# Leaving out the unread products in front of the first group norm and behind the output projection

## The chip, the cores and the metric

The kernel runs on one core of one Trainium2 chip, as a single launch. Its time is the device time of that core in microseconds (us). Three timed runs of the kernel before gave 948.5, 948.72 and 945.65 us, with a median of 948.5. A further run was taken with the profiler; it took 947.5 us.

## What is computed

Eight images of 64 channels by 16 x 16 pixels go through six layers, each added to its input. Cut to what matters:

```python
x = x + _L0_conv_ref(_gn(x), ...)   # group norm, 1x1 and 5x5 convolutions, linear attention, projection, batch norm
x = x + _L1_conv_ref(_gn(x), ...)   # group norm, 3x3 convolution with the signs of the weights
t = _to_tokens(x)                   # 256 tokens of 64 channels
t = t + _L2_attn_ref(_ln_t(t), ...) # 16 heads, three branches: causal, 128 selected tokens, a window of 32; gated, projected
t = t + _L2_ffn_ref(_ln_t(t), ...)  # 8 experts, each token takes 2
t = t + _L3_attn_ref(_ln_t(t), ...) # attention without softmax, through a 16 x 16 matrix a head
t = t + _L3_ffn_ref(_ln_t(t), ...)  # 8 experts, each image takes 2, routed by sums over all images
```

The group norm takes the mean and variance of pairs of channels over the image: `((g - m) / jnp.sqrt(s + eps))`. All arithmetic is in float32, but for a bfloat16 pass that finds the maximum of each row of scores and for the masks.

## The kernel before, in words

The work on an image is cut into three parts, and the parts of several images run beside each other. The *front* of an image goes from its input to the inputs of the attention: both convolution layers, the first layer norm and the choice of the 128 tokens. The *heads* are the attention of 16 heads in 8 pairs: products of queries and keys, their maxima, exponentials, sums and weighted values. The *back* begins with the output projection of the attention and holds the first experts and the second attention. The last experts need sums over all images and come at the end.

Time in the program is counted in steps, 16 to an image. Tables of numbers (FRONT_SLOTS, BACK_SLOTS) say in which half step each engine takes up the next piece of a front or a back, between the pieces of the heads. So the order on each engine is written out by hand. An engine runs its instructions in that order, and semaphores make it wait for the others; when TensorE waits for a piece of the front, what stands behind it waits too.

Two pieces matter here. In a front, VectorE computes mean and variance of the image, TensorE averages them over pairs of channels (L638), VectorE makes the variance of that (semaphore gn1_var), GpSimd takes the inverse root, and VectorE writes the normed image (L1418 into img, L1421 last into a part of keep) and raises gn1_done. Then TensorE runs 13 products of the 5 x 5 convolution (L649). In a back, TensorE runs the output projection (L754), VectorE adds it to the tokens and takes the statistics of the layer norm, GpSimd the inverse root, VectorE writes the normed tokens (L1439 into xp) and raises xn2. Then TensorE transposes them (L613).

In front of such waits TensorE has *unread products*: `busy` (L627) multiplies a constant matrix meank by itself, 128 x 128 in float32, into a bank of PSUM that is overwritten before it is read. In the first two images their number at each wait comes from a table (IDLE, and WAITS for the heads). From the third image on there is one group of four in front of the convolution (into side_a, L642 to L644), behind a wait for gn1_var. In the back of each of the eight images there is one group of four behind the output projection (into side_b, L758). The last part of the program has some more, in front of the routing.

Of the kernel before, what the change touches and what calls it, by code (L numbers as in the profile page):

```python
# [73 lines left out]
def build(nc, x_in, prep_in, early_in, late_in, masks_in, final_in, y_out):  # L74
    ctx = ExitStack()
    with ctx:
# [5 lines left out]
        def S(name):  # L82

            if name not in sems:
                sems[name] = ctx.enter_context(nc.semaphore("s_" + name))
            return sems[name]
# [18 lines left out]
        def cst(name):  # L105
            for table, tile in ((eo, early), (lo, late), (mo, masks), (po, prep), (fo, final)):
                if name in table:
                    a, n = table[name]
                    return tile[:, a:a + n]
# [151 lines left out]
        def bank(name, banks=1):  # L261
            return ctx.enter_context(nc.psum_tensor(name, [P, 512] if banks == 1 else [P, banks, 512], F32))
# [4 lines left out]
        SA, SB_, SC = bank("side_a"), bank("side_b"), bank("side_c")  # L267
# [329 lines left out]
        def _(pe):  # L597
            def after(n, *names):
                for name in names:
                    pe.wait_ge(S(name), n)  # L600
# [8 lines left out]
            def turn_twice(done):  # L609

                pe.sem_inc(S("pe_gap"), 1)
                for t in range(NT):
                    m = pe.transpose(SB_[:, t * P:(t + 1) * P], xp[:, t, :, :].rearrange("p x c -> p (x c)"), ident)  # L613
                m.then_inc(S(done), 1)
# [9 lines left out]
            def busy(count, bank_=PV):  # L624

                for _ in range(count):
                    pe.matmul(bank_[:, 0:P], meank[:, :], meank[:, :], start=True, stop=True)  # L627

            def busy_until(n, name):

                if n <= 2:
                    busy(IDLE[name][n - 1])

            def front(n, mean_bank=SA):
# [4 lines left out]
                    .then_inc(S("gn1_mean"), 1)  # L639
                yield  # L640
                busy_until(n, "gn1_done")
                if n > 2:  # L642
                    after(n, "gn1_var")
                    busy(4, SA)  # L644
                after(n, "gn1_done")
                if n == 1:
                    pe.wait_ge(S("conv_weights"), 5)
# [98 lines left out]
            def back(n, image):  # L746

                pe.wait_ge(S("o_summed"), image * 4 + 4)
                after(n, "sc_free")
                if image == B - 1:  # L750
                    pe.wait_ge(S("y4_kept"), BEFORE_OUT)
                for t in range(NT):
                    for g in range(4):
                        m = pe.matmul(SC[:, t * C:(t + 1) * C], oT[:, g, t * P:(t + 1) * P], w_p[:, g, :],  # L754
                                      start=(g == 0), stop=(g == 3))
                m.then_inc(S("attn_out"), 1)
                yield
                busy(4, SB_)  # L758
                after(n, "xn2")
                turn_twice("xn2_turned")  # L760
                yield
                after(n, "xnT2")
                for t in range(NT):
                    m = pe.matmul(SB_[:, t * E:(t + 1) * E], xpT[:, t * P:(t + 1) * P], cst("r2"),
                                  start=True, stop=True)
                m.then_inc(S("logits"), 1)
                yield
                pe.wait_ge(S("logit_exp"), image * 2 + 2)
                for i in range(2):
                    for x in range(2):  # L770
                        rows = slice(C * x, C * x + C)
                        m = pe.matmul((SC, SB_)[x][:, i * T:(i + 1) * T], w1[rows, 2 * x + i, :], xpT[rows, :],
                                      start=True, stop=True)
                m.then_inc(S("hidden"), 1)
                yield
                after(n, "gelu1")
                for t in range(NT):
                    for i in range(4):
                        m = pe.matmul((SC, SB_)[t][:, i * P:(i + 1) * P], hm[:, i, t * P:(t + 1) * P], w2[:, i, :],
                                      start=True, stop=True)  # L780
                    m.then_inc(S("expert_out"), 1)
                yield
                after(n, "xn3")
                turn_twice("xn3_turned")
                yield
                after(n, "xnT3")
                for t in range(NT):
                    m = pe.matmul(SB_[:, t * T:(t + 1) * T], xpT[0:C, t * P:(t + 1) * P], cst("kv3")[0:C, :],
                                  start=True, stop=True)
                    if t == 0:  # L790
                        pe.matmul(SC[:, 0:T], cst("q3")[C:P, :], xpT[C:P, :], start=True, stop=True)\
                            .then_inc(S("q3_out"), 1)
                m.then_inc(S("kv3_out"), 1)
                yield
                after(n, "kv3_normed", "q3_copied")
                kvf = kvq[:, :, :, :].rearrange("p t g d -> p t (g d)")
                for t in range(NT):
                    m = pe.matmul(SC[:, 0:P], kvf[:, t, P:2 * P], kvf[:, t, 0:P], start=(t == 0),
                                  stop=(t == NT - 1))
                m.then_inc(S("dots"), 1)  # L800
                yield
                after(n, "dots_masked")
                pe.matmul(SC[:, P:P + C], dT[:, :], cst("out3"), start=True, stop=True).then_inc(S("dots_out"), 1)
                yield
                after(n, "m3")
                for t in range(NT):
                    m = pe.matmul(SB_[:, t * C:(t + 1) * C], q3[:, t * P:(t + 1) * P], m3[:, :],
                                  start=True, stop=True)
                m.then_inc(S("attn3"), 1)
                yield  # L810
                after(n, "xn4")
                for t in range(NT):
                    m = pe.matmul(SC[0:C, 0:1], all_x4[:, image, t, :], meank[:, 0:1], start=(t == 0), stop=(t == NT - 1))
                m.then_inc(S("token_mean"), 1)
                yield
            pe.wait_ge(S("mean_set"), 1)
            busy(IDLE["loads"])
            pe.wait_ge(S("prep"), 16)
            pe.wait_ge(S("early"), 16)
            first_front = front(1, SC)  # L820
            pe.wait_ge(S("scaled"), 1)
            for i in range(13):
# [250 lines left out]
            def ahead_of_route():  # L1073
# [4 lines left out]

            ahead = ahead_of_route()
            run("PE", [first_front] + [front(n + 1) for n in range(1, B)], [back(n + 1, n) for n in range(B)],  # L1080
                ahead=ahead, scored=scored, maxed=maxed, weighed=weighed, filled=filled, turned=turned)

# [934 lines left out]
```

## Time and profile before

| what | value |
|---|---|
| median of three runs | 948.5 us |
| profiled execution | 947.5 us |
| its span, first to last instruction | 945.6 us |
| TensorE busy | 843.2 us (89%) |
| VectorE busy | 574.3 us (61%) |
| ScalarE busy | 456.3 us (48%) |
| GpSimd busy | 205.0 us (22%) |
| mean granted clock of TensorE | 0.962 of full speed |

An engine is busy while one of its own instructions runs; waiting and issuing are not counted. PE is TensorE's matrix products, PEld its weight loads, DVE VectorE, ACT ScalarE, POOL GpSimd. One float32 product leaves two records in the trace. A product's record is longer than the time to the next one, since products overlap; an end of a product is modelled. PEclk is the clock that TensorE was granted: 1.00 is 2.4 GHz, 0.50 is 1.2 GHz. Line numbers are those of the kernel before.

### The profile page before, as it was taken

The page shows a single profiled execution, that of the slowest core. Times are in us where ns is not written, and L with a number is a line of the kernel's source. Part 1 is how long each engine was busy: PE and PEld are TensorE (multiplying, and loading weights), DVE is VectorE, ACT ScalarE, POOL GpSimd, SP SyncE. Part 2 cuts the span into 40 slices and gives each one's busy share as a digit, 9 for nine tenths or more (in the row PEclk, how much of TensorE's full clock was granted, in tenths as well). Part 3 has the DMA queues.
Part 4 walks back from the last instruction along what each step waited for, and adds up shares of the span by engine and source line. Part 5 has one row for each costly group of instructions (what it writes and reads, how often), then busy time and mean ns, then how long its engine had stood idle before and what let it go on. Part 6 is the DMA issues. An engine that isn't in the chain of part 4 may idle for free.

```text
span 945.6 us, 24504 instructions
## 1 busy us (share of the span) xinstructions
PE 843.2 (89%) x10312; PEld 591.4 (63%) x10312; DVE 574.3 (61%) x1678; ACT 456.3 (48%) x764; POOL 205.0 (22%) x274
## 2 busy tenths in 40 slices
PE   9887898999999999999999999999888889879776
PEld 8775565567666766676667666766555556546553
DVE  5545534674588458845885588548864763642546
ACT  1002326463556256536553665356555655525754
POOL 1002100220124013411241124112411241131122
PEclk9999669999999999999999999999999999988988
DMA  8200000100000100000011001000010000030000
GB/s 216 38 7 1 1 7 4 38 21 26 21 21 22 26 21 22 21 27 5 24 34 27 3 22 38 21 1 21 24 37 21 21 21 21 25 76 21 1 1 24
DMA packets 25901, 24.41 MB, mean 26 GB/s; under 512 B 14752, under 2 KB 20768, under 8 KB 25664
## 3 DMA queue, kind: packets, MB, share of 16 engines
q1 hardware_dynamic: 25792, 22.85, 9.1%
q8 instruction: 82, 1.34, 0.6%
q14 instruction: 27, 0.22, 0.1%
HBM read 20.21 MB, written 2.62 MB: 24 GB/s over the span
## 4 chain that ended last, share of the span: by engine, by line
PE 54%; DVE 21%; ACT 13%; issue 5%; DMA 3%; POOL 2%; SPq 1%; DVEq 0%; POOLq 0%; ACTq 0%
PE ring L957 6%; PE side_a L649 5%; PE pv L977 5%; PE ring L906 5%; PE pv L995 4%; ACT pr L1212 4%; PE heads L896 3%; PE side_a L658 2%; DVE img L1418 2%; PE heads L939 2%; PE heads L878 2%; PE side_c L754 2%; PE ring L924 2%; DVE toks L1690 1%; PE ring L914 1%
## 5 line engine op out<-in xcount | busy, mean ns | idle before, releaser
L1212 ACT ACTIVATE pr<-ring 128x1024 f32<-128x1024 f32 (+1 forms) x128 | 120.9, 944 | 100.0 <-PE ring L924 61.0
L957 PE MATMUL ring<-kq 64*128 64x256 f32 (+2 forms) x1280 | 136.4, 341 | 4.1 <-ACT kq L1264 4.0
L957 PEld LDWEIGHTS ring<-kq 64*128 64x128 f32 x1280 | 95.4, 190 | 37.3 <-issue 20.1
L1256 ACT ACTIVATE kq<-ring 128x896 f32<-128x896 f32 x64 | 58.8, 919 | 76.0 <-PE ring L906 76.0
L1690 DVE TENSOR_REDUCE toks<-heads 128x2 f32<-128x512 f32 x64 | 44.2, 691 | 79.8 <-PE heads L924 79.4
L1715 DVE SCALAR_TENSOR_TENSOR ob<-pv,all_gates,scale 128x256 f32<-128x256 f32 x96 | 46.3, 482 | 63.3 <-PE pv L995 29.2
L582 POOL TENSOR_TENSOR toks<-ta,tb 128x128 f32<-128x128 f32 (+1 forms) x96 | 40.0, 437 | 166.1 <-DVE tb L1681 166.1
L1264 ACT ACTIVATE kq<-ring 128x256 f32<-128x256 f32 x64 | 24.6, 384 | 99.4 <-PE ring L914 98.8
L906 PE MATMUL ring<-early,toks 128*128 128x128 f32 x448 | 63.8, 284 | 8.2 <-ACT pr L1212 8.0
L545 POOL TENSOR_TENSOR oT<-ob 128x256 f32<-128x256 f32 x32 | 23.3, 728 | 212.1 <-DVE ob L1715 212.1
L1695 DVE TENSOR_REDUCE toks<-heads 128x4 f32<-128x512 f32 x64 | 44.1, 689 | 37.0 <-PE heads L939 36.6
L1248 ACT ACTIVATE toks<-heads 128x768 f32<-128x768 f32 (+1 forms) x64 | 43.1, 674 | 42.2 <-PE heads L896 30.4
L1260 ACT ACTIVATE kqb<-kq 128x896 bf16<-128x896 f32 x64 | 60.8, 950 | 2.1
L906 PEld LDWEIGHTS ring<-early,toks 128*128 128x128 f32 x448 | 51.5, 146 | 16.0 <-ACT pr L1212 13.3
L977 PE MATMUL pv<-pr,onesk 128*32 128x128 f32 (+1 forms) x2048 | 58.8, 268 | 0.3 <-DVE ob L1715 0.3
L513 POOL TENSOR_TENSOR n<-n,half 128x32 f32<-128x32 f32 x8 | 43.3, 5418 | 55.1 <-DVE n L1615 55.1
L977 PEld LDWEIGHTS pv<-pr,onesk 128*32 128x32 f32 x2048 | 50.1, 112 | 5.8 <-issue 5.5
L649 PE MATMUL side_a<-img,wc_kv 128*128 128x256 f32 x208 | 49.0, 393 | 4.9 <-DVE keep L1421 4.9
L939 PE MATMUL heads<-kqb 48*128 48x128 bf16 (+2 forms) x768 | 48.6, 233 | 4.6 <-ACT toks L1248 2.0
L924 PEld LDWEIGHTS ring<-masks 64*64 64x64 bf16 x256 | 14.5, 104 | 55.0 <-issue 34.1
L924 PE MATMUL ring<-masks 64*64 64x128 bf16 (+1 forms) x256 | 40.2, 304 | 9.0 <-ACT kq L1256 9.0
L649 PEld LDWEIGHTS side_a<-img,wc_kv 128*128 128x128 f32 x208 | 39.8, 194 | 12.1 <-DVE keep L1421 6.0
(378 smaller groups left out, 1777.9 us busy)
## 6 DMA issues: line engine op xcount, KB each, us to landing
scale<-branch_scale SPq DMA_DIRECT2D x128, 96.0 KB, 2.2
late<-in_late SPq DMA_DIRECT2D x1, 2158.5 KB, 8.5
branch_scale<-rden SPq DMA_DIRECT2D x32, 64.0 KB, 1.5
xin<-in_x SPq DMA_DIRECT2D x16, 64.0 KB, 2.2
pr<-in_prep SPq DMA_DIRECT2D x1, 602.0 KB, 3.9
y<-ob SPq DMA_DIRECT2D x8, 64.0 KB, 1.9
kq<-in_masks SPq DMA_DIRECT2D x1, 480.0 KB, 9.1
toks<-in_final SPq DMA_DIRECT2D x1, 434.0 KB, 4.4
```

The source lines that it names most:

```text
L649: pe.matmul(SA[:, 0:T], wc_kv[:, i, :], window(copy, dy, dx), start=(i == 0), stop=(i == 12))
L906: m = pe.transpose(ring[:, slot_ // 4, slot_ % 4 * P:(slot_ % 4 + 1) * P], toks[:, slot_, 2 * k:2 * k + 2, :].rearrange("p h d -> p (h d)" ...
L924: m = pe.matmul(banks[C * c:C * c + C, j, at:at + n], identb[rows, rows], (straight if c == j else over)[rows, 0:n], start=first, stop=not ...
L939: m = pe.matmul(heads[:, j, at:at + keys], kqb[rows, k % 2, Q + qt * P:Q + (qt + 1) * P], kqb[rows, k % 2, key0:key0 + keys], start=kind = ...
L957: m = pe.matmul(ring[:, j, at:at + nq], kq[rows, k, key0:key0 + P], kq[rows, k, Q + q_:Q + q_ + nq], start=r % 2 == 0, stop=at > P)
L977: m = pe.matmul(PV[32 * j:32 * j + 32, T:T + n], onesk[:, br, x, :], prob(g, j, part, a, n), start=(i == 0), stop=(i == 7))
L1212: act.activation(out, in_, ACT.Exp, scale=SCALE).then_inc(S("exp_done"), 1)
L1256: act.activation(kq[:, k, :], flat[:, 0:WIDE], ACT.Copy).then_inc(S("turned"), 1)
L1260: act.activation(kqb[:, k % 2, :], kq[:, k, :], ACT.Copy).then_inc(S("turned_bf16"), 1)
L1690: V.tensor_reduce(q_[:, 1, :, HD], heads[:, :, 0:2 * P], AX.X, ALU.max)
L1695: V.tensor_reduce(q_[:, 0, :, HD:HD + 3:2], heads[:, :, 0:2 * P].rearrange("p h (r n) -> p h r n", r=2), AX.X, ALU.max)
L1715: V.scalar_tensor_tensor(out=ob[:, g % 2, br, :], in0=PV[:, 0:T], scalar=all_gates[:, of, br:br + 1], in1=scale[:, br, :], op0=ALU.mult, o ...
```

## The change

Both kinds of groups go, with the wait for gn1_var that stood in front of the first kind. The wait for gn1_done, which follows, stays, and VectorE reaches gn1_done only after gn1_var. The unread products of the first two images and those in front of the routing stay.

```diff
                 busy_until(n, "gn1_done")
-                if n > 2:
-                    after(n, "gn1_var")
-                    busy(4, SA)
                 after(n, "gn1_done")
...
                 m.then_inc(S("attn_out"), 1)
                 yield
-                busy(4, SB_)
                 after(n, "xn2")
                 turn_twice("xn2_turned")
```

No other instruction moves against its neighbours. On TensorE in front of the fourth image's convolution, before (names are the tile written and the tiles read; ring, heads and pv hold the heads' work):

```order
L924 MATMUL ring<-masks 64x416
L957 MATMUL ring<-kq 128x128 x4
L957 MATMUL ring<-kq 128x160 x2
L627 MATMUL side_a<-meank 128x128 x4
L649 MATMUL side_a<-img,wc_kv 128x256 x13
L939 MATMUL heads<-kqb 128x128 x4
```

and now, with line numbers smaller by 3 or 4:

```order
L920 MATMUL ring<-masks 64x416
L953 MATMUL ring<-kq 128x128 x4
L953 MATMUL ring<-kq 128x160 x2
L646 MATMUL side_a<-img,wc_kv 128x256 x13
L935 MATMUL heads<-kqb 128x128 x4
```

The convolution now stands right behind the scores of the heads. On TensorE behind the first image's projection, before:

```order
L924 MATMUL ring<-masks 64x416
L957 MATMUL ring<-kq 128x128 x4
L957 MATMUL ring<-kq 128x160 x2
L627 MATMUL side_b<-meank 128x128 x4
L613 MATMUL side_b<-early,xp 128x128 x2
L939 MATMUL heads<-kqb 128x128 x4
```

and now:

```order
L920 MATMUL ring<-masks 64x416
L953 MATMUL ring<-kq 128x128 x4
L953 MATMUL ring<-kq 128x160 x2
L613 MATMUL side_b<-early,xp 128x128 x2
L935 MATMUL heads<-kqb 128x128 x4
```

The transposes of xp now stand right behind the scores.

## Rows read from the trace of the kernel before

**Rows 1.** The page: busy times of the engines; granted clock in 40 equal slices.
```profile
PE 843.2 (89%) x10312; PEld 591.4 (63%) x10312; DVE 574.3 (61%) x1678; ACT 456.3 (48%) x764; POOL 205.0 (22%) x274
PEclk9999669999999999999999999999999999988988
```
**Rows 2.** Line L627, 130 to 880 us: records, their ns (minimum/median/maximum), first and last start.
```profile
L627 PE MATMUL side_b<-meank x64: 275/275/377, 253.3 to 875.5; 128*128 128x128 f32 x64
L627 PE MATMUL side_a<-meank x48: 275/275/377, 133.7 to 605.8; 128*128 128x128 f32 x48
```
**Rows 3.** Timeline, fourth image's norm: start, us, engine, line, what [idle before, what ended it].
```profile
217.65 0.99 PE L957 MATMUL ring<-kq 64*128 64x128 f32 x12
218.57 1.16 PE L627 MATMUL side_a<-meank 128*128 128x128 f32 x8
219.98 0.41 DVE L1421 TENSOR_SCALAR keep<-xin,gm,gt 128x256 f32<-128x256 f32 x1
220.44 0.92 PE L649 MATMUL side_a<-img,wc_kv 128*128 128x256 f32 x3 [0.71 <-DVE keep L1421]
```
**Rows 4.** Timeline behind the first image's output projection.
```profile
253.30 1.16 PE L627 MATMUL side_b<-meank 128*128 128x128 f32 x8
253.72 0.74 DVE L1439 TENSOR_SCALAR xp<-t,mv,gv 128x128 f32<-128x128 f32 x2
254.61 0.41 PE L613 MATMUL side_b<-early,xp 128*128 128x128 f32 x2
```
**Rows 5.** Timeline, third image's norm.
```profile
133.23 0.41 DVE L1421 TENSOR_SCALAR keep<-xin,gm,gt 128x256 f32<-128x256 f32 x1
133.70 1.16 PE L627 MATMUL side_a<-meank 128*128 128x128 f32 x8
134.70 0.60 PE L649 MATMUL side_a<-img,wc_kv 128*128 128x256 f32 x2
```
**Rows 6.** Timeline behind the seventh image's output projection.
```profile
804.55 0.50 DVE L1439 TENSOR_SCALAR xp<-t,mv,gv 128x128 f32<-128x128 f32 x2
805.75 0.38 PE L613 MATMUL side_b<-early,xp 128*128 128x128 f32 x2
```
**Rows 7.** Timeline behind the eighth image's output projection.
```profile
876.36 0.41 PE L613 MATMUL side_b<-early,xp 128*128 128x128 f32 x2 [0.61 <-DVE xp L1439]
```
**Rows 8.** Stretches: length, busy us (records) of PE, PEld, DVE, ACT, POOL; PEclk; DMA.
```profile
95.48:98.89 3.41, 1.55 (x21) 1.17 (x18) 0.49 (x2) 2.24 (x3) 0.00 (x0) 1.00 0.00 0
13.56:16.97 3.41, 2.10 (x18) 1.97 (x18) 2.62 (x8) 1.03 (x2) 0.56 (x1) 1.00 0.97 132
85.24:88.65 3.41, 1.62 (x23) 1.43 (x23) 1.73 (x5) 1.87 (x2) 0.56 (x1) 1.00 0.00 0
30.63:34.04 3.41, 2.19 (x14) 1.73 (x14) 2.14 (x8) 0.79 (x4) 0.00 (x0) 1.00 0.37 91
```
**Rows 9.** Stretches with a group: fourth image's norm, first and eighth image's projection.
```profile
217.00:220.40 3.40, 2.73 (x48) 1.98 (x36) 2.85 (x7) 1.49 (x2) 0.00 (x0) 1.00 0.09 24
252.35:255.75 3.40, 3.25 (x39) 2.46 (x35) 1.77 (x6) 1.91 (x3) 0.90 (x2) 1.00 0.24 58
873.00:876.40 3.40, 2.79 (x23) 2.19 (x23) 1.66 (x8) 1.57 (x4) 0.70 (x1) 1.00 0.00 0
```
**Rows 10.** Timeline of PE at the end of the first stretch of rows 8.
```profile
98.34 0.40 PE L939 MATMUL heads<-kqb 48*128 48x128 bf16 x6 [1.86 <-ACT kqb L1260]
```
**Rows 11.** Stretches at half clock: the shortest and the longest.
```profile
57.94:61.35 3.41, 3.35 (x16) 3.38 (x17) 1.97 (x7) 0.77 (x2) 0.56 (x1) 0.50 0.00 0
112.55:133.03 20.48, 18.41 (x102) 12.74 (x100) 9.52 (x33) 6.39 (x9) 1.16 (x3) 0.50 0.00 1
```
**Rows 12.** Stretches right behind those of rows 9.
```profile
220.40:223.80 3.40, 3.36 (x15) 2.93 (x16) 0.25 (x1) 0.00 (x0) 0.00 (x0) 1.00 0.51 142
255.75:259.15 3.40, 2.96 (x34) 1.79 (x33) 2.68 (x10) 1.26 (x6) 0.09 (x1) 1.00 0.24 79
876.40:879.80 3.40, 2.62 (x28) 1.00 0.00 0
```

## The prediction

> **What bounds the kernel now.** I read the busy times and the granted clock of the page first. TensorE is busy for 843.2 of 945.6 us, far ahead of VectorE's 574.3 (61%), and its clock stands at 9 tenths or more in nearly all slices [rows 1]. So the time of the middle of the program is to a large part what TensorE needs for its matrix products, and it stays so only as long as the clock is at the upper of its two levels (2.4 and 1.2 GHz). Then I read the line that writes the unread products (L627), from 130 to 880 us, to count those that go: 64 records in side_b and 48 in side_a [rows 2]. A float32 product of this size leaves two records, so a group of four is 8 records: 64 / 8 = 8 groups behind the output projection, 48 / 8 = 6 in front of the group norm, from the third image on. Last I read the timeline around such groups, to see whether TensorE goes on at once behind them or still waits.
>
> **What goes, and what of it lies on the path.** One group begins at 218.57 and its last product ends 1.16 later; the scores before it end at 218.64, so that a group is worth 1.09 us of TensorE [rows 3]. All 14 make 15.3 us. Almost none of that is on the path.
>
> *In front of the group norm.* In the fourth image the group is over at 219.73, but VectorE's last instruction of the norm (L1421) ends at 220.39, and the convolution (L649) begins at 220.44 after 0.71 us of idle time [rows 3]. The same 0.71 stands in the four images after it. Taking the group out there gives nothing; TensorE idles from 218.64 to 220.44, 1.80 us, where it idled 0.71. The third image is the exception: L1421 ends at 133.64, before the group begins at 133.70, and the convolution follows the group at 134.70 without a gap [rows 5]. There the group is all delay: it is worth 1.00 us.
>
> *Behind the projection.* In the first image the group runs from 253.30 to 254.46, VectorE's xp ends at 254.46, and the transposes (L613) start at 254.61 [rows 4]. The 0.15 between is what xp takes to reach TensorE in every such place. Gain nothing, new idle time about 1.2 us. Five more images show the same 0.14 to 0.15. The seventh image differs: xp is there at 805.05, so the transposes could start at 805.20 and start at 805.75 [rows 6]: 0.55 us. In the last image the transposes wait 0.61 anyway [rows 7]: nothing.
>
> So the direct gain is 1.00 + 0.55 = 1.55 us. No wait is added: the wait for the variance that goes is followed by one for the finished norm, which includes it. The order on the other engines stays as it is.
>
> **What the idle time costs: the clock.** Twelve places (5 + 6 + 1) exchange products nobody reads for idle time, and the question is whether the clock falls there. The trace of before shows no such place without its products, so I take the nearest: stretches of 3.4 us at the full clock in which TensorE had little to do. The clock fell behind the ones with 1.55 and 2.10 us of busy time, and it held behind the ones with 1.62 and 2.19 [rows 8]. In all I found eight such stretches with a fall behind them, at 2.10 or less, and six at 1.62 to 2.19 with none. With their groups taken out (minus 1.09), the worst stretches of the changed kernel have 2.73 - 1.09 = 1.64 in front of the norm, 3.25 - 1.09 = 2.16 behind the projection and 2.79 - 1.09 = 1.70 in the last image [rows 9]. All three lie where falls and non-falls mix; today, at 2.7 to 3.3, they lie clear of it. Busy time is a coarse measure (ends are modelled), so I go by the mixture: even odds for a stretch that lies that badly, less for others. I take 0.3 for each of the five in front of the norm, 0.35 for each of the six behind the projection, 0.6 for the last: 1.5 + 2.1 + 0.6 = 4.2 falls, where the bounds are 0 and 12.
>
> The idle time itself is short: 1.8 us at most. The Trainium skill (TensorE: Matmul & The Clock Gate, "Why this matters for your kernels") warns only of idle gaps between bursts that are longer than any of these, and by it none of the twelve would cost anything: 947.5 - 1.55 = 946.0. This trace disagrees: the longest gap in the stretch that ends at 98.89, behind which the clock fell, is 1.86 us, ending at 98.34 [rows 10].
>
> **Price of a fall.** The shortest time at half clock here lasts 3.41 us, the longest 20.48 [rows 11]. At half clock TensorE does in 3.41 us the work of 1.7, so at most 1.7 are lost; what it would have waited in them anyway comes off. Behind the norm it has the convolution, busy 3.36 of 3.40: 1.7. Behind the projection 2.96 of 3.40: 1.7 - 0.44 = 1.26. In the last image 2.62 of 3.40: 1.7 - 0.78 = 0.92 [rows 12]. The floor is 0 (another engine's wait hides it), the ceiling 10.2 (half of 20.48). I stay at the short one, since these stretches are dense and dense work brought the clock back after 3.41 us at 61.35, and let one in three last twice as long, a factor of 1.33. That gives (1.5 x 1.7 + 2.1 x 1.26 + 0.6 x 0.92) x 1.33 = 5.75 x 1.33 = 7.6 us.
>
> **Sum.** The profiled execution took 947.5 us (span 945.6 and 1.9 around it). 947.5 - 1.55 + 7.6 = 953.6. The three timed runs have a median of 948.5, 1.0 above the profiled one, but one of them is at 945.65; I forecast 953.
>
> **Rivals.**
> *The clock holds.* TensorE idles where it used to multiply for nothing, and the clock doesn't notice, or falls once. Then the direct gain remains: 946.0, or 947.5 with one fall. For it: the held stretch at 1.62 is as poor as the new ones, and the six places behind the projection stand above the highest stretch that fell. Against it: the mixture, at twelve places. The section of the Trainium skill named above would have it so. This is the case on the other side, no slower than before. It decides if fewer than two falls happen. Chance 0.22.
> *Falls that last.* At half clock the dense work doesn't bring the clock back soon, as from 112.55 to 133.03. Two such times instead of short ones cost up to 10.2 each; with waits in them I reckon 6 more each: 965. For it: the work behind the projection is made up of many small products with waits between. Against it: every image up to the eighth brings its dense convolution [rows 12]. Chance 0.08.
> *The groups were in the way more often than the gaps show.* If everything behind a group moved forward with it, all 14 would give 14 to 15 us: 933. Against it: the waits behind them end with VectorE's xp and norm, which no group feeds. Chance 0.05.
> The forecast itself, two to seven falls of mostly short length, has 0.65.
>
> **How the numbers follow.** A measurement of this kernel tells about 0.3%, 2.85 us, from no change. Of the forecast's 0.65 about 0.10 ends within that (two or three cheap falls), 0.55 above it. The first rival ends within it (0.17), or by the spread of the runs below it (0.05). With the second (0.08 slower) and third (0.05 faster): slower 0.63, same 0.27, faster 0.10. The likeliest case alone spans 949 to 959. The range has to take in the held clock at 946 and leaves out the lasting falls and the third rival: 946 to 960.
>
> **What would show it.** In the changed kernel's profile: the clock's row with half levels inside 215 to 830 us, where there is none today; about four, just behind the idle time in front of a convolution or behind a projection, the last image's the surest. The convolution or the products behind such a fall twice as long as now. The idle time before L649's first product 1.8 us in five images, before the projection's transposes about 1.2 in six. The third image's convolution about 1.0 us earlier against the products before it, the seventh's transposes 0.55. I am wrong if the clock holds through all of that and the time stays at 946 to 948, or if the time rises with the clock's row unchanged.

## The result, and the profile of the changed kernel

The changed kernel takes 957.84 us (median of five runs, 954.28 to 959.65), and the kernel before takes 948.5 (944.36 to 948.72) beside it. The ratio is 1.0106, with a 95% interval of 1.0074 to 1.0137: slower by 1.1%. The run with the profiler took 956.16 us, 8.7 more than that of before (947.5), and its span is 954.4 (945.6 before). Line numbers after the change are smaller by 3 or 4.

The page of the changed kernel, busy times and granted clock:

```profile
PE 839.6 (88%) x10200; PEld 584.3 (61%) x10200; DVE 574.3 (60%) x1678; ACT 456.6 (48%) x764; POOL 204.9 (21%) x274
PEclk9999679999999999999999999999998979979788
```

Against [rows 1] TensorE has 112 records less, the 14 groups of 8, but its busy time went down by only 3.6 us where 15.3 were taken out. The clock's row says why: it stood at 9 from slice 7 to slice 35, and now has an 8 at slice 31 (from 716 us) and a 7 at slice 33 (from 764). The 3.4 us falls at 255 and 450 are too short to show in it; the windows show them.

Windows of the changed kernel (start and end, length, busy us and records of PE, PEld, DVE, ACT and POOL; granted clock; DMA share, GB/s). The fourth image's norm, the first, third and sixth image's projection and the last image's, each with the half-clock stretch behind it where there was one, and one more at 763.63:

```profile
215.86:219.26 3.40, 1.64 (x40) 1.01 (x28) 2.85 (x7) 1.49 (x2) 0.00 (x0) 1.00 0.09 24
251.20:254.60 3.40, 2.17 (x31) 1.49 (x27) 1.77 (x6) 1.92 (x3) 0.90 (x2) 1.00 0.15 48
255.04:258.46 3.42, 3.42 (x28) 2.23 (x28) 1.83 (x8) 1.37 (x6) 0.00 (x0) 0.50 0.17 59
446.20:449.60 3.40, 2.17 (x28) 1.40 (x30) 2.29 (x6) 1.25 (x2) 0.90 (x2) 1.00 0.31 108
449.60:453.02 3.42, 3.42 (x28) 1.92 (x18) 2.12 (x10) 1.37 (x6) 0.48 (x2) 0.50 0.09 32
726.09:729.49 3.40, 2.17 (x31) 1.49 (x27) 1.58 (x5) 1.92 (x3) 0.90 (x2) 1.00 0.31 68
729.50:736.32 6.82, 6.82 (x46) 4.41 (x45) 3.62 (x14) 2.72 (x8) 0.60 (x2) 0.50 0.13 35
763.63:773.87 10.24, 9.24 (x97) 6.33 (x97) 2.81 (x6) 3.71 (x4) 6.79 (x5) 0.50 0.01 2
879.69:883.09 3.40, 1.70 (x15) 1.21 (x15) 1.67 (x8) 1.57 (x4) 0.70 (x1) 1.00 0.00 0
883.10:889.92 6.82, 6.35 (x36) 4.14 (x38) 3.44 (x18) 4.38 (x10) 0.00 (x0) 0.50 0.00 1
```

The stretches without their groups are as sparse as [rows 9] less 1.09 made them: 1.64, 2.17 and 1.70. Behind the first of them, in front of a convolution, the clock held, as at the other four such places. Behind three of the six projections and in the last image it fell. So four falls came at the places where products went, and a fifth at 763.63, where none did. The same 2.17 us of busy time stands in front of the transposes of the second, fourth and fifth image, behind which the clock held.

The timeline of the changed kernel (start, us, engine, line, what; idle before, and what ended it) at the third image's norm, the fourth's, and behind the first, seventh and eighth projection:

```profile
132.04 1.03 PE L953 MATMUL ring<-kq 64*128 64x128 f32 x12
133.15 1.57 PE L646 MATMUL side_a<-img,wc_kv 128*128 128x256 f32 x6
...
219.30 2.02 PE L646 MATMUL side_a<-img,wc_kv 128*128 128x256 f32 x8 [1.80 <-DVE keep L1417]
...
253.46 0.41 PE L613 MATMUL side_b<-early,xp 128*128 128x128 f32 x2 [1.23 <-DVE xp L1435]
...
813.59 0.41 PE L613 MATMUL side_b<-early,xp 128*128 128x128 f32 x2 [0.37 <-DVE xp L1435]
...
883.05 0.63 PE L613 MATMUL side_b<-early,xp 128*128 128x128 f32 x2 [1.70 <-DVE xp L1435]
```

In the kernel before, the same scores at the third image's norm:

```profile
132.59 1.18 PE L957 MATMUL ring<-kq 64*128 64x128 f32 x12
```

In front of the third image's convolution the scores now start at 132.04 and the convolution at 133.15, 1.11 later; before, it was 132.59 to 134.70, 2.11, with the group between [rows 5]. That is the 1.00 of the direct gain. In the fourth image TensorE waits 1.80 where it waited 0.71 [rows 3], in the first projection 1.23. In the seventh it now waits for xp itself (0.37), so that the group there had been in the way [rows 6].

Idle time without a fall costs nothing at this projection: from the fourth image's convolution to the first image's transposes it is 219.30 to 253.46, 34.16 us, and was 220.44 to 254.61, 34.17 [rows 3, 4]. The idle time that this stretch holds is the 1.23 at its end. The 1.80 in front of the norm ends where it begins; e1 and e2 below have stretches that hold such idle times whole.

What a fall costs stands right behind it. PE in the half-clock stretch at 255.04, and the same instructions before:

```profile
255.22 1.51 PE L991 MATMUL pv<-pr,v 128*32 128x256 f32 x16
256.66 1.01 PE L885 MATMUL heads<-w_s,selH 64*128 64x192 f32 x4
```

```profile
256.30 0.86 PE L995 MATMUL pv<-pr,v 128*32 128x256 f32 x16
257.09 0.60 PE L889 MATMUL heads<-w_s,selH 64*128 64x192 f32 x4
258.12 0.70 PE L957 MATMUL ring<-kq 64*128 64x256 f32 x4 [0.43 <-ACT kq L1264]
```

The two take 1.7 times as long, and part of that goes into the 0.43 that TensorE used to wait for kq next.

Cut at the starts of the convolutions and transposes (after; before), the 8.8 us of span came so:

| from, to | after | before | difference | us at half clock, after / before |
|---|---|---|---|---|
| start to 4th image's convolution | 219.30 | 220.44 | -1.14 | 37.5 / 37.5 |
| to the 5th's | 97.45 | 96.59 | +0.86 | 3.4 / 0 |
| to the 6th's | 96.64 | 97.15 | -0.51 | 0 / 0 |
| to the 7th's | 98.54 | 96.39 | +2.15 | 3.4 / 0 |
| to the 8th's | 97.26 | 96.22 | +1.04 | 0 / 0 |
| to the 6th projection's transposes | 119.16 | 120.40 | -1.24 | 0 / 0 |
| to the 7th's | 85.24 | 78.56 | +6.68 | 17.1 / 0 |
| to the 8th's | 69.46 | 70.61 | -1.15 | 13.7 / 17.1 |
| to the end | 71.35 | 69.24 | +2.11 | 23.5 / 17.3 |

In all it is 98.6 us at half clock against 71.9. Sections without a fall in either kernel differ by up to 1.24. The largest item holds two falls: 6.82 us behind the sixth projection, and the 10.24 us from 763.63 on, where no products were taken out. What stands in front of the second, in the changed kernel (SP's issue of the scale's way to memory and back, VectorE, and PE):

```profile
750.71 0.34 SPq L482 DMA_DIRECT2D branch_scale<-rden  x1
752.26 1.69 SPq L485 DMA_DIRECT2D scale<-branch_scale  x4
...
757.60 0.48 DVE L1711 SCALAR_TENSOR_TENSOR ob<-pv,all_gates,scale 128x256 f32<-128x256 f32 x1 [4.21 <-issue]
...
764.25 1.65 PE L892 MATMUL heads<-w_cn,cnH 64*128 64x384 f32 x4 [2.17 <-DVE toks L1687]
```

and in the kernel before:

```profile
747.82 0.34 SPq L482 DMA_DIRECT2D branch_scale<-rden  x1
749.37 1.70 SPq L485 DMA_DIRECT2D scale<-branch_scale  x4
...
753.05 0.48 DVE L1715 SCALAR_TENSOR_TENSOR ob<-pv,all_gates,scale 128x256 f32<-128x256 f32 x1 [2.54 <-issue]
...
759.70 0.92 PE L896 MATMUL heads<-w_cn,cnH 64*128 64x384 f32 x4 [0.50 <-DVE toks L1691]
```

From the issue of the read back to VectorE's use of it passed 5.34 us (752.26 to 757.60), against 3.68 (749.37 to 753.05). VectorE's work behind it was late, TensorE waited 2.17 for toks instead of 0.50, and then the clock was at half. The profile names "issue" as what ended VectorE's wait; in the program this instruction waits for the scale to be back, and in both traces it starts 0.08 us after the last of the four reads has landed.

### The profile page after: what moved, and what is told of

Read it like the earlier page. It is cut to its first block, busy times and chain, and to the rows that moved or that the text cites. A ratio compares the mean times of both kernels' runs of the same rounds, so it can differ in the third digit from the quotient of the medians.

```text
span 954.4 us, 24280 instructions
## 1 busy us (share of the span) xinstructions
PE 839.6 (88%) x10200; PEld 584.3 (61%) x10200; DVE 574.3 (60%) x1678; ACT 456.6 (48%) x764; POOL 204.9 (21%) x274
## 3 DMA queue, kind: packets, MB, share of 16 engines
q8 instruction: 81, 1.33, 0.6%
## 4 chain that ended last, share of the span: by engine, by line
PE 54%; DVE 22%; ACT 12%; issue 6%; DMA 4%; POOL 2%; SPq 1%; DVEq 0%; POOLq 0%; ACTq 0%
PE ring L953 6%; PE side_a L646 5%; PE pv L973 5%; PE ring L902 4%; PE pv L991 4%; ACT pr L1208 3%; PE heads L892 3%; DVE img L1414 2%; PE side_a L655 2%; PE heads L874 2%; PE heads L935 2%; DMA scale<-branch_scale 2%; PE side_c L751 2%; PE ring L910 2%; PE ring L920 1%
## 5 line engine op out<-in xcount | busy, mean ns | idle before, releaser
L953 PE MATMUL ring<-kq 64*128 64x256 f32 (+2 forms) x1280 | 138.9, 345 | 2.8 <-ACT kq L1260 2.7
L953 PEld LDWEIGHTS ring<-kq 64*128 64x128 f32 x1280 | 97.6, 193 | 36.1 <-issue 20.7
L1676 DVE TENSOR_TENSOR ta<-toks,ropec 128x256 f32<-128x256 f32 (+1 forms) x48 | 18.4, 383 | 48.9 <-ACT toks L1244 48.9
```

Source lines behind the costliest of these rows:

```text
L953: m = pe.matmul(ring[:, j, at:at + nq], kq[rows, k, key0:key0 + P], kq[rows, k, Q + q_:Q + q_ + nq], start=r % 2 == 0, stop=at > P)
```

## The experiments

My theory: time follows the half-clock stretches that begin at unfilled idle places. Its rivals were that the idle time itself costs, and, once 763.63 was seen, that DMA trips by chance did it (a trip is the way of the scale to memory and back).

**e1: only the groups in front of the norm go.**

```diff
-                if n > 2:
-                    after(n, "gn1_var")
-                    busy(4, SA)
```

> Only the six groups in front of the first group norm are left out; those behind the projection stay. Clock theory (the loss is the clock falling where TensorE idles): the changed kernel's profile shows no fall at any of these five idle places, so few here too: 1.0 us gained at the third image, 0 to 2 falls of 1.7 us, 946 to 951 us. Idle theory (each of the twelve new idle places costs the same, about 0.9 us, whatever the clock does): 5 x 0.9 - 1.0 = 3.5 more than before, 952. Chance theory (the loss is DMA round trips that came out longer): like before, 944 to 949.

Measured: 954.11 us (949.26 to 958.41) against 947.55, ratio 1.0067 (1.0029 to 1.0105). Windows and PE's timeline of e1:

```profile
408.44:411.84 3.40, 1.60 (x29) 1.00 (x18) 3.02 (x7) 1.32 (x2) 0.00 (x0) 1.00 0.07 19
411.84:415.25 3.41, 3.41 (x9) 2.69 (x10) 0.07 (x1) 0.00 (x0) 0.00 (x0) 0.50 0.50 150
473.28:476.69 3.41, 2.15 (x23) 1.18 (x20) 1.53 (x8) 1.30 (x2) 0.70 (x1) 1.00 0.03 6
476.69:480.10 3.41, 3.41 (x21) 1.95 (x21) 2.50 (x6) 1.67 (x3) 0.00 (x0) 0.50 0.00 0
606.42:609.82 3.40, 1.60 (x15) 1.30 (x16) 2.81 (x7) 0.86 (x1) 0.00 (x0) 1.00 0.13 29
609.82:613.23 3.41, 3.41 (x9) 2.70 (x8) 0.00 (x0) 0.00 (x0) 0.00 (x0) 0.50 0.42 105
```

```profile
218.94 0.70 PE L646 MATMUL side_a<-img,wc_kv 128*128 128x256 f32 x2 [1.80 <-DVE keep L1418]
...
253.10 0.41 PE L613 MATMUL side_b<-early,xp 128*128 128x128 f32 x2
...
315.38 0.48 PE L646 MATMUL side_a<-img,wc_kv 128*128 128x256 f32 x1 [1.80 <-DVE keep L1418]
...
411.71 1.55 PE L646 MATMUL side_a<-img,wc_kv 128*128 128x256 f32 x3 [1.80 <-DVE keep L1418]
...
476.66 0.58 PE L606 MATMUL side_a<-early,xn 128*64 128x128 f32 x2 [0.82 <-DVE xn L1436]
```

The time lay above what the clock theory allowed and nearer to the rival's. The trace decides between them: all five places have the same 1.80 us of idle time. From the fourth image's convolution to the fifth's (218.94 to 315.38) and on to the sixth's (411.71) it is 96.44 and 96.33 us, each with a new idle time at its end and no fall; before, these sections took 96.59 and 97.15. So the idle time by itself cost nothing. Behind the idle time that ends at 411.71 the clock fell 0.13 us into the convolution, and in the eighth image's convolution (at 609.82) it fell too, as it did at no norm of the changed kernel. Two more falls, at 476.69 and 763.41, stand where no product was taken; in front of the first TensorE had waited 0.82 (last row). This profile's span is 5.8 us longer than that of before. Two sections carry that: from the sixth to the seventh image's convolution 101.00 us instead of 96.39, and from the sixth to the seventh projection's transposes 82.17 instead of 78.56. Both hold falls, and both hold late DMA trips (6.70 and 6.69 us from the end of rden to the first use in the one, 6.30, 6.88 and 6.18 in the other).

**e2: only the groups behind the projection go.**

```diff
-                busy(4, SB_)
```

> Only the eight groups behind the output projection are left out; those in front of the group norm stay. Clock theory: falls behind about half of the first six projections and in the last image, as in the changed kernel's profile: most of the loss, 952 to 958 us. Idle theory: 7 x 0.9 - 0.55 = 5.8 more than before, 954. The two are told apart here by the clock's record and by the spacing of equal instructions where the clock holds: idle theory has them farther apart at every such place, clock theory only behind falls. Chance theory: like before.

Measured: 956.25 us (948.46 to 961.14), ratio 1.0091 (1.006 to 1.0121). Windows of e2, first and eighth projection:

```profile
252.63:256.03 3.40, 2.17 (x29) 1.53 (x26) 1.92 (x5) 1.58 (x3) 0.90 (x2) 1.00 0.24 82
256.03:259.44 3.41, 3.41 (x27) 2.13 (x27) 1.72 (x7) 1.37 (x6) 0.00 (x0) 0.50 0.18 56
880.67:884.08 3.41, 1.36 (x10) 0.71 (x10) 1.59 (x8) 1.88 (x5) 0.70 (x1) 1.00 0.00 0
884.08:890.90 6.82, 6.69 (x37) 4.23 (x38) 3.44 (x18) 5.00 (x12) 0.00 (x0) 0.50 0.01 4
```

PE's timeline of e2, from the seventh image's convolution over the fourth projection's transposes to the eighth's convolution:

```profile
512.90 0.48 PE L649 MATMUL side_a<-img,wc_kv 128*128 128x256 f32 x1 [0.71 <-DVE keep L1420]
...
547.06 0.30 PE L613 MATMUL side_b<-early,xp 128*128 128x128 f32 x1 [1.23 <-DVE xp L1438]
...
609.11 0.48 PE L649 MATMUL side_a<-img,wc_kv 128*128 128x256 f32 x1 [0.71 <-DVE keep L1420]
```

Four of the six places fell (256.03, 450.59, 645.15, 730.48), and the last image. At the fourth projection the clock held, and this section with its 1.23 of idle time takes 96.21 us, against 96.22 before: the spacing that the idle theory asked for isn't there. The time lies in the clock theory's range, but 954 of the idle theory lies inside it as well, so that the time alone doesn't tell the two apart. Which of the two kinds of groups carries more of the loss isn't shown: the intervals of e1 and e2 overlap, and the two parts don't add up (0.67% and 0.91% against 1.06% together).

**e3: the groups behind the sixth to eighth projection go.**

```diff
-                busy(4, SB_)
+                if image < 5:
+                    busy(4, SB_)
```

> Only the groups behind the projections of the sixth, seventh and eighth image are left out. In the changed kernel's profile 6.7 of the 8.8 us come between the sixth and the seventh image's projection, and 2 more in the last image. Clock theory, with dear falls where the fronts have ended: 950 to 956 us, with falls near 729 and 883 us. If that stretch was only an unlucky DMA round trip: 947 to 950. Idle theory: 2 x 0.9 - 0.55 = 1.3 more than before, 949.

Measured: 948.45 us (946.39 to 952.36), ratio 1.0014 (0.9989 to 1.0038): no difference. Windows of e3 at the sixth projection:

```profile
724.40:727.80 3.40, 2.21 (x28) 1.16 (x20) 2.37 (x5) 2.03 (x3) 0.68 (x2) 1.00 0.09 24
727.83:731.24 3.41, 3.08 (x38) 1.82 (x38) 2.13 (x6) 1.21 (x7) 0.19 (x1) 1.00 0.39 115
```

With the same 1.23 us of idle time, and 2.21 us busy where the changed kernel had 2.17, the clock held here, and there was no fall near 763 either: the scale's way took 5.21 us in this run. In the last image the clock fell at 878.13, 1.75 us behind the start of the transposes, for 3.41 us. So the 6.68 us of the changed kernel's largest section do not follow from the removed groups alone. The clock theory's 950 to 956 missed; the time is what the reading by the DMA had forecast, 947 to 950.

**e4: groups of two instead of four.**

```diff
-                    busy(4, SA)
+                    busy(2, SA)
...
-                busy(4, SB_)
+                busy(2, SB_)
```

> All groups stay, with two products instead of four. TensorE then is busy about 2.2 us of the worst 3.4 us in front of the norm and in the last image, 2.7 behind the projection. Clock theory: nearly all falls are gone, and half of the products that stood in the way at the third and the seventh image: 945 to 949 us. Idle theory: half of the idle time, so half of the loss: 952 to 953.

Measured: 950.48 us (946.2 to 959.05), ratio 1.0039 (1.0006 to 1.0072), between the theories. None of the places lost its clock in the middle of the program. The one fall there stands once more where VectorE was late. In the last image the clock fell at 882.83, 2.97 us behind the start of the transposes. Windows of e4:

```profile
756.55:759.95 3.40, 1.07 (x26) 0.64 (x26) 3.29 (x8) 1.09 (x3) 1.48 (x1) 1.00 0.00 0
759.95:763.36 3.41, 3.40 (x16) 1.98 (x20) 1.11 (x3) 0.81 (x1) 3.41 (x1) 0.50 0.02 5
```

In this run the scale's way took 6.61 us. Over all ten profiles, in this round of the seventh image, those with 6.30 or more (the changed kernel, e1, e2, e4) have a fall between 759.95 and 764.61, and those with 5.80 or less (before, e3, e5 to e8, at 5.21 to 5.80) have none. In e6 to e8 this proves little, since they have unread products there. That is agreement, not an experiment on the DMA: I made none that lengthens this trip alone.

**e5: before, without the two groups that were in the way.**

```diff
-                if n > 2:
+                if n > 3:
...
-                busy(4, SB_)
+                if image != 6:
+                    busy(4, SB_)
```

> The kernel before without the two groups that stood in the way there: the one in front of the third image's norm and the one behind the seventh image's projection. All that fill idle time stay. Clock theory: the direct gain of 1.0 + 0.55 us and no new falls, 945 to 947 us where before is 947.5. If even these two keep the clock up: 948 to 951, with a fall near 134 or 806 us.

Measured: 946.87 us (944.06 to 951.29) against 948.12, ratio 0.9994 (0.9969 to 1.0019). The 1.55 us of the direct gain are not resolved.

**e6 to e8: more unread products, not fewer.** If unfilled idle places cost the clock, filling those that were still empty should gain. e6 is e5 with products in front of waits of the sixth to eighth image's late work, where before lost its clock from 843 on:

```diff
+            LATE_WAITS = {("S", 6, 7): 3, ("H", 7, 4): 2, ("S", 7, 7): 6}
...
+                if image == 7:
+                    pe.wait_ge(S("y_biased"), image * NT + 2)
+                    busy(7, SB_)
                 after(n, "xn3")
...
-                after(n, "kv3_normed", "q3_copied")
+                after(n, "q3_copied")
+                busy({6: 9, 7: 3}.get(image, 0), SC)
+                after(n, "kv3_normed")
...
+                busy(7 if image == 7 else 0, SC)
                 after(n, "xn4")
...
             def free(users, user):
 
+                busy(LATE_WAITS.get(user, 0), SA)
```

> As e5, with unread products added in the longest idle times of the last third: 2 to 9 in front of seven waits (scores of the seventh and eighth image at 736 and 815 us, queries at 760, the second attention's normed keys at 769 and 905 (3 in the last image, 9 at 842 in the one before it), the last image's second layer norm at 891 and last one at 910). The kernel before spends 37 us at half clock from 840 us on, the changed one about 39 and 10 more at 764. Clock theory: the falls at 843, 891 and 908 go, and so does the one near 763 when a DMA round trip is long; about 25 us less at half clock at 0.3 us each: 938 to 942 us. Idle theory (idle TensorE time costs by itself, filled or not): 945 to 948.

Measured: 941.32 us (939.61 to 948.77), ratio 0.9947 (0.9919 to 0.9975): in the clock theory's range and below the idle theory's. Window of before, and of e6:

```profile
840.00:905.00 65.00, 54.20 (x552) 34.63 (x553) 24.28 (x72) 38.29 (x96) 14.77 (x13) 0.84 0.06 15
```

```profile
840.00:905.00 65.00, 55.60 (x629) 38.08 (x626) 27.77 (x89) 40.20 (x99) 16.82 (x14) 1.00 0.05 16
```

The clock went from 0.84 to 1.00, and the same 65 us hold more of VectorE's work (27.77 us against 24.28). Of PE's 77 more records 55 are those of the added products. From the seventh image's transposes to the end of the span e6 takes 132.1 us, and before took 139.8, with 6.2 and 34.3 us at half clock.

e7 adds to e6 products at the waits of the first two images, around the 20.48 us of [rows 11]:

```diff
-                        gn2_stats=(4, 1), gn2_done=(9, 2), x2=(1, 0), xn1=(8, 4), xnT1=(1, 0), small_copied=(1, 0),
-                        score_read=(3, 0), selected=(5, 2), pick_ready=(2, 3))
+                        gn2_stats=(4, 1), gn2_done=(9, 7), x2=(1, 0), xn1=(8, 6), xnT1=(1, 0), small_copied=(1, 0),
+                        score_read=(3, 0), selected=(5, 3), pick_ready=(2, 3))
...
-            WAITS = {("H", 0, 1): 5, ("B", 0, 0): 3, ("A", 0, 0): 6, ("B", 0, 1): 3, ("A", 0, 1): 1, ("H", 0, 6): 2,
-                     ("S", 0, 1): 3}
+            WAITS = {("H", 0, 1): 5, ("B", 0, 0): 4, ("A", 0, 0): 6, ("B", 0, 1): 4, ("A", 0, 1): 7, ("H", 0, 6): 5,
+                     ("S", 0, 1): 3, ("A", 0, 2): 4, ("A", 0, 3): 6, ("S", 0, 0): 2}
```

> As e6, with 22 more unread products in front of waits of the first two images, from 87 to 128 us, where the kernel before is at half clock from 99 to 109 and from 113 to 133 us. Clock theory: most of these 31 us go up to the full clock, at 0.3 us each 9 us less than e6, minus some 2 us where a product turns out to be in the way: 930 to 936 us. If the front of the second image waits for VectorE and ScalarE anyway: as e6.

Measured: 938.62 us (935.41 to 944.84), ratio 0.9909 (0.987 to 0.9948). The edit adds 31 products, not the 22 of the expectation. The time is 2.6 above the range that I gave: behind five of the new or longer groups (at 100.67, 105.67, 107.47, 115.12 and 120.49 us) TensorE had no idle time left, or 0.03, so some of the products were in the way.

e8 is e7 with fewer products where they were in the way, and more in the routing, the late images and the third image's norm:

```diff
-            IDLE = dict(loads=24, route1=4, route2=12,
+            IDLE = dict(loads=24, route1=7, route2=15,
...
-            WAITS = {("H", 0, 1): 5, ("B", 0, 0): 4, ("A", 0, 0): 6, ("B", 0, 1): 4, ("A", 0, 1): 7, ("H", 0, 6): 5,
-                     ("S", 0, 1): 3, ("A", 0, 2): 4, ("A", 0, 3): 6, ("S", 0, 0): 2}
+            WAITS = {("H", 0, 1): 5, ("B", 0, 0): 4, ("A", 0, 0): 6, ("B", 0, 1): 2, ("A", 0, 1): 7, ("H", 0, 6): 3,
+                     ("S", 0, 1): 3, ("A", 0, 2): 2, ("A", 0, 3): 3, ("S", 0, 0): 2}
...
-                if n > 3:
+                if n > 2:
...
-                    busy(4, SA)
+                    busy(3 if n == 3 else 4, SA)
...
-                busy({6: 9, 7: 3}.get(image, 0), SC)
+                busy({6: 11, 7: 3}.get(image, 0), SC)
...
-                busy(7 if image == 7 else 0, SC)
+                busy({6: 2, 7: 9}.get(image, 0), SC)
```

> As e7, with the early products cut where no idle time stood behind them in its trace (7 fewer of the second image's heads), three put back in front of the third image's norm (0.98 idle there now), and 12 more where idle time was left behind a group late in the program: two kinds of last layer norm, the keys of the second attention and the routing. Clock theory: about 2 us less of work in the way and 5 to 10 us less at half clock: 934 to 938 us. If what is left comes from DMA round trips and from the end of the program: as e7, 937 to 940.

Here 9 early products are cut, not the 7 of the expectation.

Measured: 937.33 us (936.88 to 943.2) against 948.03, ratio 0.9893 (0.9864 to 0.9923): 1.1% faster than before, the lowest median of all. The intervals of e7 and e8 overlap, and 937.33 lies in both ranges of the expectation, so it isn't shown that e8 gains on e7. The clock's row of e6, e7 and e8:

```profile
PEclk8999679999999999999999999999999999999998
```

```profile
PEclk9999899999999999999999999999999999998998
```

```profile
PEclk8999999999999999999999999999999999999998
```

e6 has lost the 8s at the end that before has [rows 1] but keeps a 6 and a 7 in slices 5 and 6; e7 has an 8 there, and e8 a 9.

**Time against clock.** Half-clock time is 2 x (1 - mean clock) x span. Over 132 runs of all these kernels and of before, a straight line gives time = 929.4 + 0.268 x half-clock us, with a correlation of 0.93 and a scatter of 2.0 us. The mean half-clock time is 70 to 74 us for before, 100.1 for the changed kernel, 88.4 for e2, 29.7 for e7 and 27.2 for e8. Within the runs of one and the same kernel the slope comes out the same, 0.278. e1 doesn't fit: with 77.0 us it should take 950.0 and takes 954 (4.5 us over the line in the mean of its runs). e2 lies 2.5 above it.

The traces show what else there is. Take the seven sections of the table from the fourth image's convolution to the eighth's transposes, in the profiles of before, of the changed kernel and of e1 to e5. Fit to each section a length of its own, a price for a us at half clock, and one for a us by which trips took more than 5.15 us to the landing of the last read (where VectorE used the scale at once). That gives 0.33 (standard error 0.03) and 0.65 (0.08), and leaves a scatter of 0.5 us. Of the 7.8 us that the changed kernel takes longer over these sections, 6.8 then come from the clock and 1.0 from late trips. In e1 (7.3 us longer) it is 3.4 and 4.1. By this fit late trips are a second cost beside the clock. Of 32 trips 9 took more than 6 us in e1, 8 in e2, 8 in e4, 8 in e7 and 7 in e8, and 2 to 4 in the others. One profile of each doesn't show whether that is chance, but e1 and e2 lie above the line in the mean of all their runs. What makes trips late isn't shown.

## Why the prediction was right, and what in it was not

The forecast was 953 and slower; it came to 957.84 in the median and 956.16 in the profiled run.

*The direct gain, 1.55 us.* Right in its places: the third image gained its 1.00, and in the seventh the transposes now wait for xp. Too small for the runs to show (e5).

*Idle time costs nothing by itself.* Right where the clock held: 34.16 against 34.17 us with a new 1.23 in it in the changed kernel, 96.44 and 96.33 against 96.59 and 97.15 with a new 1.80 in e1. The held-clock rival was right on this, and wrong on the clock.

*4.2 falls.* Four came. Their spread was off. Over the changed kernel, e1, e2 and e3, places in front of the norm fell 2 times in 10, where I had 0.3, and places behind the first six projections 7 times in 13, where I had 0.35. So four in one profile is partly luck: none came in front of a norm where I had 1.5, three behind projections where I had 2.1. The last image fell in the changed kernel, in e2 and a little later in e3, but its fall is no proof: e5, which keeps that group, fell at 877.38 too. That the stretches lie where falls and non-falls mix was borne out: behind the six projections of the changed kernel the same 2.17 us busy fell three times and held three times. The clock fell behind idle times of 1.23 and, in e1, of 1.80 us. By the section of the Trainium skill that the prediction names (TensorE: Matmul & The Clock Gate, "Why this matters for your kernels"), none of them should have fallen.

*The price of a fall.* This term was set somewhat too high. I had 1.26 behind a projection. The section with the fall at 255.04 takes 97.45 us, and 97.51 in e2 with a fall at the same place; in before, e1, e3, e4 and e5, without one, it takes 96.44 to 96.66: about 0.9 for the fall. By the line over all runs 3.41 us at half clock cost 3.41 x 0.268 = 0.91, by the fit to the sections 1.1. The next section with a fall (at 449.60) grew by 2.15, so one section alone doesn't give the price. Part of the slower products goes into waits that were there anyway. The factor of 1.33 for longer falls was fair: of four falls two lasted 6.82, which makes 1.5. All four have 20.5 us at half clock, 20.5 x 0.268 = 5.5 us (6.8 by the fit), where I had 7.6.

*What was missing.* The fall at 763.63, 10.24 us long, in the section that grew by 6.68. No step of the prediction had it, because it looked only at places where products go. (The section also holds the 6.82 us behind the sixth projection, which I had in the sum.) A DMA trip that came late made VectorE late and TensorE idle, and then the clock fell; the trace of before has a short trip there and no fall. In e1, e2 and e4 the same fall came with 6.30 us or more, in e3 without the groups behind the sixth and seventh projection it didn't. That the trip was the cause is argued from this agreement, and no experiment shows it. In the sum the two errors offset: 5.5 - 1.55 = 4.0 us for what I had reckoned, and the rest of the 8.7 is this fall, the longer trips themselves, and the spread of single sections. That the sum came out 2.6 us below the profiled run, and not further off, is in part luck.

*Open.* Whether the missing groups make a long DMA trip likelier, by moving the time at which it is issued, was not tested. e7 and e8, which keep nearly all groups, have as many late trips as e1 and e2, so missing groups aren't the only thing that goes with them. The 4.5 us by which e1 lies above the line fit its late trips in the one profile that there is of it; its other runs have no trace. Why the clock held behind one place and fell behind another of the same busy and idle time stays open too.

## What to carry to other kernels

Where TensorE sets the pace, look at the clock's row before judging matrix products that nobody reads: at waits with little other work they can be worth more than they cost, and it pays to fill the empty waits (here 1.1%) rather than to empty the filled ones (1.1% the other way). Put them only where idle time is left behind them, and check that in the timeline: a group with no wait behind it is plain delay. When single sections of a profile carry a difference, compare several profiles before giving it a cause.

## What was not expected of the hardware

The way of the scale to memory and back, from the end of rden to the landing of the last read, took between 4.93 and 7.35 us in 320 rounds of ten profiles (quartiles 5.13, 5.21 and 5.54), with the same bytes each time. A trip that is 1.7 us late seems to cost more than that, with a fall of the clock behind it: it stands in the changed kernel's section that grew by 6.68 us, beside the fall behind the sixth projection. And the clock fell behind stretches of 3.4 us with 2.15 to 2.17 us busy, in which TensorE had waited no longer than 0.82 (e1, 476.66) or 1.23 us at a time; the shortest such wait that the prediction showed was 1.86 [rows 10].
